# Row maxima of tiles 0 to 2 chunk by chunk from the first key product on, a third row-maxima buffer, and query copies spread over two DMA queues

### Which function is being tuned?

```python
qkv = hidden_states @ Wqkv
q = qkv[..., :nH * d].reshape(B, S, nH, d)
k = qkv[..., nH * d:nH * d + d]
v = qkv[..., nH * d + d:]
scores = jnp.einsum('bqhd,bkd->bhqk', q, k) * scale
scores = jnp.where(causal[None, None], scores + alibi[None], NEG_INF)
probs = jax.nn.softmax(scores, axis=-1)
attn = jnp.einsum('bhqk,bkd->bqhd', probs, v).reshape(B, S, H)
return attn @ Wo
```

### What was edited?

The list of early maxima takes 28 of the 32 pieces of tile 2 instead of 12, and goes through the query chunks: chunk 0 of tiles 0, 1 and 2 first. Its first three pieces stand ahead of the keys' product of the second half, and all four query chunks of the second half are interleaved with it (three before). `rowmax` gets a third buffer. The bias rows and one of the two copies of each high part of the first half are issued on the queue of ScalarE, and the 1 MB load of `wo1` goes behind the copies of the first half.

```diff
-EARLY_THIRD = 12
+EARLY_THIRD = 28
+RM_BUFS = 3
...
-    return [first[0:2] + second[0:1],
-            second[1:4], first[2:4] + second[4:5], second[5:8], first[4:6] + second[8:9],
-            second[9:12], first[6:8] + second[12:13], second[13:15], first[8:] + second[15:],
-            third[0:3], third[3:6], [turn] + third[6:8], third[8:EARLY_THIRD]]
+    return [first[0:2] + second[0:1], second[1:4],
+            first[2:4] + second[4:5], second[5:8], third[0:3], third[3:6],
+            first[4:6] + second[8:9], second[9:12], first[6:8] + second[12:13], second[13:],
+            first[8:] + third[6:8], third[8:11], [turn] + third[11:13], third[13:16],
+            third[16:19], third[19:22], third[22:25], third[25:EARLY_THIRD]]
...
-            sp.dma_start(wo1_raw[:], A["wo1"]).then_inc(wo1_in, 16)
...
-                sp.dma_start(f32(qt[(slice(HIGH2, HIGH2 + PD), *rest)]), f32(q_high_of(n))).then_inc(q_in[f], 16)
+                if n >= CHUNKS:
+                    sp.dma_start(f32(qt[(slice(HIGH2, HIGH2 + PD), *rest)]), f32(q_high_of(n))).then_inc(q_in[f], 16)
...
-            bias_rows_in(0)
             key_rows_in(0)
             for n in range(CHUNKS):
                 queries_in(n)
-            bias_rows_in(1)
             key_rows_in(1)
+            sp.dma_start(wo1_raw[:], A["wo1"]).then_inc(wo1_in, 16)
...
-                b = t % 2
+                b, r = t % 2, t % RM_BUFS
...
-                    if n == 0 and t >= 2:
-                        dve.wait_ge(shift_ready, t - 1)
+                    if n == 0 and t >= RM_BUFS:
+                        dve.wait_ge(shift_ready, t - RM_BUFS + 1)
...
-            q_low(CHUNKS)
-            early_maxima(0)
-            for f in range(1, CHUNKS):
-                for k in range(KC):
-                    early_maxima(KC * (f - 1) + k + 1)
-                    if k == 0:
-                        if f == 1:
-                            k_low(1)
-                        else:
-                            q_low(CHUNKS + f - 1)
+            for place in range(len(early)):
+                early_maxima(place)
+                if place == 2:
+                    k_low(1)
+                if place in (6, 10, 14):
+                    q_low(place // KC + CHUNKS - 1)
             q_low(2 * CHUNKS - 1)
...
             def q_high(n):
                 act.wait_ge(q_done, n + 1)
                 split_hi(q_high_of(n), QP[n % 2], q_hi_ready, SCALE)
+                if n < CHUNKS:
+                    act.wait_ge(q_hi_ready, n + 1)
+                    act.dma_start(f32(qt[HIGH2:HIGH2 + PD, pairs(n), span(0)]), f32(q_high_of(n))).then_inc(q_in[n], 16)
...
+            act.wait_ge(down_done, 2 * NJ)
+            act.wait_ge(rows_ready, 2)
+            bias_rows_in(0)
             for t in range(HALF, NT):
                 post_apply(1, t, Y1[:, t - HALF, :])
...
             q_high(3)
+            bias_rows_in(1)
             keys_values(1)
...
-            pe.wait_ge(nt_ready[2], NT)
-            keys(1)
-            queries(4, whole)
-            turn_values(1)
             pe.wait_ge(mask_ready, 1)
             pe.wait_ge(kt_in, 16)
             pe.wait_ge(qrow_in, 16)
             pe.wait_ge(k_ready, 1)
             early_items(0)
-            for f in range(1, CHUNKS):
+            pe.wait_ge(nt_ready[2], NT)
+            keys(1)
+            early_items(1)
+            for f in range(CHUNKS):
                 for k in whole:
                     queries(CHUNKS + f, [k])
-                    early_items(KC * (f - 1) + k + 1)
+                    early_items(KC * f + k + 2)
+                if f == 0:
+                    turn_values(1)
```

More of the change, by code:

```diff
@@ L277, in build @@
         den = sb("den", [P, NT, 3, H0])
-        rowmax = sb("rowmax", [P, 2, 2, 2, PAIRS])
+        rowmax = sb("rowmax", [P, RM_BUFS, 2, 2, PAIRS])
         wshift = sb("wshift", [P, 2, 2, 2, PAIRS])
@@ L792, in row_maxima @@
                     dve.wait_ge(s1_done, use + 1)
-                    if n == 0 and t >= 2:
-                        dve.wait_ge(shift_ready, t - 1)
+                    if n == 0 and t >= RM_BUFS:
+                        dve.wait_ge(shift_ready, t - RM_BUFS + 1)
                     if masked_on_dve(t, n):
                         dve.tensor_tensor_reduce(s1_bank(use)[:, 0:kw], s1_bank(use)[:, 0:kw], late[:, BANK - kw:BANK],
-                                                 1.0, -3e38, ALU.add, ALU.max, rowmax[:, b, part, q, j:j + 1])\
+                                                 1.0, -3e38, ALU.add, ALU.max, rowmax[:, r, part, q, j:j + 1])\
                            .then_inc(s1_read, 1)
                     else:
-                        dve.tensor_reduce(rowmax[:, b, part, q, j:j + nh],
+                        dve.tensor_reduce(rowmax[:, r, part, q, j:j + nh],
                                           s1_bank(use)[:, 0:nh * kw].rearrange("p (h k) -> p h k", h=nh), X, ALU.max)\
@@ L806, in row_maxima @@
                     dve.wait_ge(s1_read, use + 1)
-                    m = rowmax[:, b, 0, :]
+                    m = rowmax[:, r, 0, :]
                     if (t + 1) * P > BANK:
-                        link(dve.tensor_tensor(wshift[:, b, 0, :], rowmax[:, b, 0, :], rowmax[:, b, 1, :], ALU.max))
+                        link(dve.tensor_tensor(wshift[:, b, 0, :], rowmax[:, r, 0, :], rowmax[:, r, 1, :], ALU.max))
                         m = wshift[:, b, 0, :]
@@ L1068, in _, with bias_rows_in @@
                         post_apply(1, t, Y1[:, t, :])
+            def bias_rows_in(h):
+                if h:
+                    act.wait_ge(qrow_in, 16 * h)
+                act.dma_start(f32(qt[BIAS_AT:BIAS_AT + D1, :, span(h)]),
+                              f32(rows[:, h * CHUNK_ROWS:(h + 1) * CHUNK_ROWS])).then_inc(qrow_in, 16)
             def q_high(n):
```

### What did one profiled run look like?

The page is one execution under the profiler, slowest core; times in us unless marked ns, Lnnn a source line. Parts: engine busy times, 40 slices in busy tenths (PEclk is TensorE's granted clock), DMA queues, the critical chain, the costliest instruction groups (busy, mean ns, idle before and its releaser), DMA issues.

```text
span 770.8 us, 9718 instructions
## 1 busy us (share of the span) xinstructions
PE 740.6 (96%) x3570; PEld 513.1 (67%) x3570; DVE 451.4 (59%) x1017; ACT 360.7 (47%) x606; POOL 265.7 (34%) x215
## 2 busy tenths in 40 slices
PE   6999998999999999999998899999999999999996
PEld 4468887888888788788876455555555454343884
DVE  5667875421211424611668898777887888234685
ACT  3545655433343433332320555555565666887122
POOL 2665556654358565433500301012100103021233
PEclk9999999999999999999999999999999999999998
DMA  8902001252322232220593870001000000000011
GB/s 331 371 28 97 1 1 41 110 185 82 108 95 85 82 123 82 82 83 0 87 150 46 104 106 3 1 2 54 3 1 1 2 1 1 15 0 1 1 55 55
DMA packets 15988, 51.55 MB, mean 67 GB/s; under 512 B 2435, under 2 KB 3331, under 8 KB 14534
## 3 DMA queue, kind: packets, MB, share of 16 engines
q1 hardware_dynamic: 15942, 50.95, 23.8%
HBM read 41.11 MB, written 2.10 MB: 56 GB/s over the span
## 4 chain that ended last, share of the span: by engine, by line
PE 82%; DVE 8%; POOL 3%; DMA 3%; issue 2%; ACT 1%; SPq 0%; POOLq 0%; DVEq 0%
PE psum L1335 10%; PE psum L1337 9%; PE psum L1336 9%; PE psum L1582 8%; PE psum L1495 8%; PE psum L1594 8%; PE psum L1366 7%; PE psum L1368 7%; PE psum L1367 7%; PE psum L1340 4%; DMA qt<-ql 3%; DVE psum L797 2%; POOL wo_raw L1217 2%; PE psum L1585 2%; DVE rowmax L801 2%
## 5 line engine op out<-in xcount | busy, mean ns | idle before, releaser
L1156 ACT ACTIVATE probs<-psum 128x512 f32<-128x512 f32 x288 | 160.9, 603 | 90.6 <-PE psum L1582 58.5
L1175 POOL TENSOR_TENSOR rstd<-ve,mhalf 128x1 f32<-128x1 f32 x64 | 37.1, 579 | 324.8 <-DVE ve L623 316.1
L1495 PE MATMUL psum<-kt,qt 112*128 112x512 f32 (+3 forms) x384 | 129.8, 395 | 3.6 <-DMA qt<-ql 1.5
L801 DVE TENSOR_REDUCE rowmax<-psum 128x1 f32<-128x512 f32 (+2 forms) x176 | 113.7, 685 | 23.0 <-PE psum L1495 11.0
L1210 POOL TENSOR_TENSOR wf_lo<-wf_raw,wf_hi 128x1536 fp32r<-128x1536 f32 x28 | 98.1, 3504 | 74.4 <-ACT wf_hi L949 74.3
L1582 PE MATMUL psum<-qt,kt 112*128 112x512 f32 x288 | 120.0, 439 | 2.1 <-DVE mt_lo L774 1.6
L1582 PEld LDWEIGHTS psum<-qt,kt 112*128 112x128 f32 x288 | 53.2, 189 | 62.2 <-ACT probs L1156 50.0
L695 DVE TENSOR_TENSOR hid<-silu,psum 128x512 f32<-128x512 f32 x28 | 19.2, 687 | 127.3 <-PE psum L1368 116.3
L1495 PEld LDWEIGHTS psum<-kt,qt 112*128 112x128 f32 x384 | 70.4, 193 | 29.9 <-DVE rowmax L797 10.3
L797 DVE CUSTOM_DVE_ANT_0 psum<-psum,late 128x512 f32<-128x512 f32 (+1 forms) x128 | 77.5, 647 | 18.2 <-PE psum L1495 17.3
L1366 PE MATMUL psum<-mt_hi,wf_hi 128*128 128x512 f32 x224 | 87.6, 391 | 0.3 <-PE psum L1337 0.3
(11 more groups left out here) (158 smaller groups left out, 1302.7 us busy)
## 6 DMA issues: line engine op xcount, KB each, us to landing
wf_raw<-in_wf SPq DMA_DIRECT2D x28, 768.0 KB, 4.4
wo_raw<-in_wo SPq DMA_DIRECT2D x9, 1024.0 KB, 12.5
x<-in_x SPq DMA_DIRECT2D x8, 256.0 KB, 8.1
wq_raw<-in_wq SPq DMA_DIRECT2D x8, 256.0 KB, 4.7
qt<-qh SPq DMA_DIRECT2D x8, 256.0 KB, 11.7
qt<-mt_hi SPq DMA_DIRECT2D x8, 256.0 KB, 11.9
out<-x SPq DMA_DIRECT2D x8, 256.0 KB, 2.0
we_raw<-in_we SPq DMA_DIRECT2D x4, 382.0 KB, 7.0
```

The costliest lines, as they stand in the source:

```text
L801: dve.tensor_reduce(rowmax[:, b, part, q, j:j + nh], s1_bank(use)[:, 0:nh * kw].rearrange("p (h k) -> p h k", h=nh), X, ALU.max)\
L1156: act.activation(probs[:, use % P_BUFS, :], s2_bank(use), ACT.Exp).then_inc(p_ready, 1)
L1495: ins = pe.matmul(dst[:, i * kw:(i + 1) * kw], qt[0:STK, j + i, cols(t)], kt[:, q, k0:k0 + kw], start=(i == 0), stop=not diagonal, skip_gr ...
```

### What were the times without the change?

| what | value |
|---|---|
| time, median of 3 | 769.72 us (769.02 to 771.22) |
| time of the profiled execution | 773.18 us |
| its span | 770.8 us |
| TensorE matmul busy | 740.6 us (96%) |
| VectorE busy | 451.4 us (59%) |
| ScalarE busy | 360.7 us (47%) |
| chain of waits, by engine | PE 82%, DVE 8%, POOL 3%, DMA 3% |
| mean granted TensorE clock | 0.99 |

### What happened to the run time?

The edit hardly moved the run time (+0.25%).

The changed kernel takes 772.76 us (median of 17 runs, 770.96 to 774.98), the kernel before 769.75 us (17 runs, 768.39 to 772.74). The ratio is 1.0025 with a 95% interval of 1.0014 to 1.0036, which is 1.9 us of 769.75. The two medians alone lie 3.0 us apart; but the kernel before itself moved by 1.5 us from one series of runs to the next (medians of 771.19 and 771.27 us in the two series of the experiments), so the loss is clear and its size isn't known to better than 1 to 3 us. Each ratio of an experiment is to the runs of the kernel before in the same series. The forecast was 764.7 us.

A forecast was written before the change was run, and what follows sets the result against it. VectorE, behind it TensorE, was taken to set the pace from the second half's query projections to the end of tile 2's maxima. Gain 6 us, less 1 us for the later first slot: 5 us, 764.7 us, range 759.5 to 770.

The forecast's parts named there:

- that gives VectorE some 7 us: Second half's query projections, ahead of the first slot: the change fills both VectorE pauses, giving VectorE some 7 us.
- The first one: VectorE's idle 5.40 us ahead of its first maxima, behind the keys' product and a query chunk on TensorE; claimed filled.
- The second pause: VectorE's idle 1.23 us at 413.65, about 2.2 with two more gaps, until the last low part lands; claimed filled.
- The cost of the moved pieces: Ahead of the first slot: 16 pieces of tile 2 at 0.52 us each add 8.3 us to VectorE.
- The gain behind the first slot: Slots carry 16 pieces less: between TensorE's 2.9 us and VectorE's 8.3 us gained, of which 6 taken.
- 1 us lost ahead of the first slot: First slot, at 428.24 before, should start at about 429 to 430; 1 us deducted from the gain.
- The other side that was named: Early stretch leaves VectorE idle as before, first slot 8 us later, end about 773 us; slower given 0.09.
- ScalarE's extra issues: Second half's norms: delayed by these issues and ScalarE's wait for the last down product; part of the 773 us case.

### Why was the prediction wrong?

**The main cause.** The change moves 16 pieces of tile 2's maxima from the slots, the stage that makes the shifted scores and where most of VectorE's time is hidden behind TensorE, into the way to the first slot, where VectorE sets the pace. In traces of the changed kernel with and without them the 16 pieces make the way from the first key product, with which the attention begins, to the first slot 5.66 us longer (58.19 against 52.53) and what follows 3.15 us shorter, 2.5 us net. Timed, the change without them stands at 0.9987 of the kernel before, with them at 1.0025, and these pieces alone, put on the unchanged kernel, cost 0.46%, of which an unknown part is a lower granted clock.

**The term that was sized wrong first: "that gives VectorE some 7 us".** The prediction took two idle stretches of VectorE, 5.40 and about 2.2 us, for time that would be filled. VectorE was idle for 1.73 us less between the first key product and the first slot (8.85 against 10.58). The step that failed is that starting the maxima earlier fills these pauses. The first one was closed in front, and reopened as pauses of 1.63, 0.99 and 0.82 us: TensorE still had the keys' product and four query chunks to make in the same stretch, and what is put ahead of them lets VectorE wait for them later. Without the 16 pieces the changed kernel reached its first slot no earlier, 52.53 us behind the first key product against 51.76 in the unchanged one, with new waits of 0.46 and 2.05 us at the end. The second pause isn't there in every execution. It was read from one of 773.18 us, 3.4 us above the median, with a mean granted clock of 0.72 from 412 to 418 us; a second profile of the same kernel shows 1.00 and no such pause, and in two further traces that keep the old order and the old copies there it is 0.66 us and none.

**The cost of the moved pieces was right.** 16 pieces of 0.52 us were put at 8.3 us; VectorE's busy time ahead of the first slot rose by 8.16 us. With only 1.7 us of idle time to take them, the first slot came 6.4 us later and not 1 to 2 us.

**The gain behind the first slot was taken too high: 6 us out of 2.9 to 8.3.** What follows the first slot came to 339.33 us. That is 3.15 us less than in the change without the 16 pieces (342.48), 3.23 us less than in the first profile of the kernel before (342.56), and 4.22 us less than in its second profile, where the clock fell behind the first slot. So the low end of the span was right. The prediction read VectorE's 18.18 busy us of 20 as holding TensorE back, although the same row shows TensorE busy for 19.78. With VectorE relieved by 16.1 us in the slots of the unchanged kernel (it took the maxima of 52 pieces over 128 keys only) and all of TensorE's products kept, only 3.15 us came back, nearly all of it in the first 20 us. So VectorE did hold TensorE back there, but for a short time. Ahead of the first slot the same relief in the changed kernel, 6.83 us, brought 4.52 us: two thirds of a VectorE microsecond counted there, on average a fifth in the slots. In the first 20 us of its slots the changed kernel also had new waits of TensorE, 0.55 us for ScalarE's exponentials and 0.83 us for row maxima, and TensorE was busy for 18.62 us against 19.78.

**The sum.** Forecast: 1 us lost ahead of the first slot, 6 gained behind it. Against the second profile of the kernel before, from an execution of 770.95 us: 6.43 lost, 4.22 gained, and 0.31 us from an earlier start of the stretch, 1.90 us slower; the timed ratio of 1.0025 is 1.9 us. Of the 6.43 us lost 5.66 come with the 16 pieces, and 0.77 were there without them. Of the 4.22 us gained some 1.0 us isn't the change's doing but goes with a fall of the clock in that profile.

**The other side that was named** had the end right, 773 us, by a first slot 8 us later with VectorE as idle as before. That is near what happened: 6.43 us later, and 8.85 us idle against 10.58. But the pauses of VectorE that stayed have TensorE's products behind them, and the reason named first, ScalarE's extra issues, is real and small: with the copies alone on the unchanged kernel VectorE waits 0.88 us for ScalarE at one of the second half's norms where it waited 0.39, the first slot comes some 0.8 us later, and the timed ratio was 1.0011, with an interval from 0.9997 to 1.0024 that shows no clear loss.

**What stays open.** Whether the 3.2 us behind the first slot came from the 16 products that TensorE no longer makes there or from VectorE's relief wasn't separated: relief of VectorE alone, by twice as much, gave the same 3.15 us. Whether the copies cost 0.1% of the whole time or nothing isn't settled; only a single trace shows the 0.8 us. The new order and the third buffer were run only together with the copies. And how much falls of the granted clock add to or take from each timed difference is known for single profiles only.

### What carries over to other kernels?

Before work is moved into an idle gap, ask which other engine's work made the gap and whether that work goes away; if it is only put elsewhere in the same stretch, so is the gap, and here 1.7 of a hoped-for 7 us were filled. An engine that is busy for nine tenths of a stretch need not set its pace: relieve that engine alone in an experiment and see how much of a microsecond comes back, and where (0.66 in one stretch; 0.20 on average in the next, nearly all in its first 20 us). A busy time near 100% hides this: TensorE's hardly moved there while it made 103 products in place of 91. Take small gaps from a profile only if its own time lies near the median, and count stretches from an event that the change doesn't touch.

### What did the runs show of the hardware?

The granted clock of TensorE falls to half (1.2 GHz) for about 3.4 us in some executions, at places that differ for the same kernel: in one profile of the kernel before around 414 to 417 us, behind a pause of 1.52 us, in the other around 427 to 430 us, behind one of 1.64 us. With the copies alone it fell at 429 to 433 us, and with the 16 pieces alone it was at half from 426 to 436 us. The changed kernel had a pause of 1.66 us ahead of its first slot as well and kept 1.00 from 391 to 440 us. Part of what seemed a shifted start of the attention is the clock too: the three traces whose first key product stands at 371.69 to 372.17 us have no fall of the clock between 20 and 30 us, and the five where it stands at 373.38 to 375.04 us have one. The first profile's way to the first slot was 2.5 us longer than the second's (54.22 against 51.76), pause and clock together, which is as much as the whole effect under study.
